# Cross attention: softmax sums copied straight from ACT's queue, half the broadcast, division and addition in separate groups

## Chip, cores and metric

One core of one Trainium2 chip runs the whole program. The metric is the device time of one execution in microseconds, lower is better. Before the change it was 2138.9 us, the median of 3 runs (2136.0 to 2139.07).

## The reference, cut to what matters

The program is a decoder of two layers, six stages in all. The change touches the second, a cross attention of 8 batches and 16 heads with 16 channels each, over 512 positions of target and source:

```
dot  = einsum('bhdt,bhds->bhts', q, k) / sqrt(16)
dot  = mask * dot - (1 - mask) * 1e6
amap = softmax(dot, axis=-1) * mask
out  = einsum('bhts,bhds->bhdt', amap, v)
x    = x + out
```

## The kernel before, in words

The function `cross_attend` works through 8 batches (numbered 0 to 7) of 4 groups (0 to 3), and a group is 4 heads. Every engine has its own loop over batches and groups, written in one `batch` function for each engine, and what orders them against each other are semaphores. The first batch is written out, then `by_batch` runs a hardware loop over pairs of batches (four batches on SP, six on the other engines), and the last batches are written out again.

PE does three things in a group: 16 score products of the group that is three ahead (`scores_for_max`, L895), from which DVE takes the negative maximum of each row (`maxima`, L969); 16 transposed score products of the group itself, in pairs (`scores`, L912), of which ACT takes the exponential in eight units of two (L1028, buffers for two units in PSUM); and the products of probabilities and values (`values`, L904). The values carry a column of ones for each head, so one row of the product is the sum of the softmax's denominators. ACT reads this product out of PSUM into `total` after the second unit of the next group (`read_out`, L1014). The first read-out of a batch waits until the residual of the batch two before has been added (`x_done`), because `total` has two buffers.

The maxima are transposed on PE (L880), read by ACT between the third and fourth unit (`read_max`, L1020), split into three bf16 parts by POOL and placed by three DMAs into rows of `q` (`place_max`, L1052 to L1068). PE needs them before it starts that group, two groups later than POOL places them.

At the end of a batch the four groups' sums must become an inverse on every row of `total`. This happens during the next batch:

- SP, in group 1 (`spread_sums`, L811 to L816): once the last read-out is done, four DMAs write the sum rows to DRAM; SP waits until they have landed, and one DMA loads them into `den`, spread over 128 partitions.
- DVE, after the maxima of group 2 (`inverse`, L974 and L976): reciprocal and product with the mask.
- SP, in group 3 (`spread_inverses`, L821 to L826): one DMA writes them to DRAM, SP waits, and four DMAs of 256 KB each broadcast a head's inverses over its 32 rows of `inv`.
- POOL, in group 3 after `place_max`: `divide` (L1074, a product with `inv`), then `add_residual` (L1080), which frees `total` and releases SP's store of x.
- SP, at the end of the batch: `store_x` (L807), a wait for it, `load_x` of the next batch (L802).

SP also loads the operands of the group that is six ahead, nine DMAs a group (`load`, L793 to L798). It issues all of this in the order of the program, so what stands behind a wait goes out only after it:

```python
load(b + ahead_b, ahead_g, (GROUPS * s + g + LOADED) % SLOTS)
...
if g == 1:
    spread_sums(b - 1, 1 - s)
if g == 3:
    spread_inverses(b - 1)
...
store_x(b - 1, 1 - s)
```

The sum row of head h in a group is partition 32 h + 16; the 16 rows ahead of it are the head's channels, and the 15 behind it are not used.

Of the kernel before, what the change touches and what calls it, by code (L numbers as in the profile page):

```python
# [22 lines left out]
BF16 = mybir.dt.bfloat16  # L23
# [686 lines left out]

def cross_attend(nc, x_in, mask_den, q_parts, k_parts, q_mask, k_mask, v_aug, max_rows, sums, inverses, ident_dram, x_out):

# [9 lines left out]
    with Stage(nc, "xatt") as st:  # L722
# [32 lines left out]
        out_read = st.sem("out_read")  # L755
        sums_stored = st.sem("sums_stored")
        sums_loaded = st.sem("sums_loaded")
# [26 lines left out]
        with nc.Block() as block:  # L784
            @block.sync
            def _(sp):
# [21 lines left out]

                def spread_sums(b, s):

                    sp.wait_ge(out_read, 1 + GROUPS * (b + 1))  # L811
                    for h in range(GROUP):
                        row = ROW_TILE * h + HD
                        sp.dma_start(sums[b, h:h + 1], total[s][row:row + 1].rearrange("p g t -> p (g t)")).then_inc(sums_stored, 16)
                    sp.wait_ge(sums_stored, 16 * GROUP * (b + 1))
                    sp.dma_start(den[:], sums[b].rearrange("h (j c) -> (h j) c", j=ROW_TILE)).then_inc(sums_loaded, 16)  # L816

                def spread_inverses(b):

                    sp.wait_ge(inv_done, b + 1)  # L820
                    sp.dma_start(inverses[b].rearrange("h (j c) -> (h j) c", j=ROW_TILE), den[:]).then_inc(inv_stored, 16)  # L821
                    sp.wait_ge(inv_stored, 16 * (b + 1))
                    sp.wait_ge(ratio_done, 1 + b)
                    sp.sem_inc(sp_seen, 1)
                    for h in range(GROUP):
                        sp.dma_start(inv[ROW_TILE * h:ROW_TILE * (h + 1)].rearrange("p g t -> p (g t)"),  # L826
                                     inverses[b, h:h + 1].to_broadcast([ROW_TILE, GROUPS * D])).then_inc(inv_loaded, 16)

                def batch(b, s, first):
                    known = isinstance(b, int)  # L830
                    for g in range(GROUPS):
                        n = GROUPS * b + g
                        ahead_b, ahead_g = (g + LOADED) // GROUPS, (g + LOADED) % GROUPS
                        if not known or GROUPS * b + g + LOADED < N_GROUPS:
                            if not first or g > 1:
                                sp.wait_ge(out_full, 2 + S_TILES * (n - 1))
                            load(b + ahead_b, ahead_g, (GROUPS * s + g + LOADED) % SLOTS)
                        if first:
                            continue
                        if g == 1:  # L840
                            spread_sums(b - 1, 1 - s)
                        if g == 3:
                            spread_inverses(b - 1)
# [8 lines left out]
                for n in range(LOADED):  # L852
                    sp.wait_ge(consts, n + 1)
                    load(n // GROUPS, n % GROUPS, n)
                sp.wait_ge(consts, SLOTS + 2)
                for s in range(2):
                    load_x(s, s)
                by_batch(sp, batch, 2)
                spread_sums(B - 1, 1)
                spread_inverses(B - 1)  # L860
# [99 lines left out]
            def _(dve):  # L960
# [11 lines left out]
                def inverse(b):  # L972
                    dve.wait_ge(sums_loaded, 16 * (b + 1))
                    nc.vector.reciprocal(den[:], den[:]).then_inc(den_step, 1)  # L974
# [4 lines left out]
                def batch(b, s, first):  # L979
                    for g in range(GROUPS):  # L980
                        if not isinstance(b, int) or GROUPS * b + g + AHEAD < N_GROUPS:
                            maxima(GROUPS * b + g + AHEAD, (g + AHEAD) % GROUPS)
                        if not first and g == 2:
                            inverse(b - 1)
# [18 lines left out]
            def _(act):  # L1003
# [6 lines left out]
                def read_out(b, s, g):  # L1010
                    act.wait_ge(out_full, 2 + S_TILES * (GROUPS * b + g + 1))
                    if g == 0:
                        act.wait_ge(x_done, b + 1)
                    nc.scalar.activation(total[s][:, g], out_ps[:], ACT.Copy).then_inc(out_read, 1)  # L1014

                def read_max(m, g):
# [26 lines left out]
            def _(pool):  # L1043
# [38 lines left out]
                def batch(b, s, first):  # L1082
                    for g in range(GROUPS):
                        m = GROUPS * b + g + AHEAD - 1
                        if not isinstance(b, int) or m < N_GROUPS:
                            place_max(m, g + AHEAD - 1, (GROUPS * s + g + AHEAD - 1) % SLOTS)
                        if not first and g == 3:
                            divide(b - 1, 1 - s)
                            add_residual(b - 1, 1 - s)
# [4 lines left out]
                for s in range(2):  # L1094
                    nc.gpsimd.memset(x[s][:], 0.0).then_inc(consts, 1)
                for m in range(AHEAD - 1):
                    place_max(m, m, m)
# [1021 lines left out]
def build(nc, a, out):  # L2119

    def scratch(name, shape, dt=F32):
# [8 lines left out]
    v_aug = scratch("v_aug", [B, GROUPS, P, S_TILES * GROUP * 2 * HD])  # L2130
    max_rows = scratch("max_rows", [2, GROUP * S_TILES, PARTS, P], BF16)
    cross_project(nc, x1, a["ctx"], a["mask"], a["mask_cols"], a["xattn_wq"], a["xattn_bq"], a["xattn_wk"], a["xattn_bk"],
                  a["xattn_wv"], a["xattn_bv"], q_parts, k_parts, q_mask, k_mask, v_aug)
    sums, inverses = (scratch(n, [B, GROUP, GROUPS * D]) for n in ("sums", "inverses"))
    cross_attend(nc, x1, a["mask_den"], q_parts, k_parts, q_mask, k_mask, v_aug, max_rows, sums, inverses, a["ident"], x2[0:N])

# [90 lines left out]
```

## Time and profile before

| | |
|---|---|
| median of 3 runs | 2138.9 us (2136.0 to 2139.07) |
| the profiled execution | 2134.3 us, its span 2132.6 us |
| PE busy over the span | 1793.9 us (84%) |
| DVE, ACT, POOL busy | 975.3, 650.6, 510.4 us |
| mean granted clock of PE | 0.915 |
| cross attention | from about 300 to 788 us of the span |

The span runs from the first to the last instruction; the device time of the same execution is 1.7 us longer. The busy shares are means over six stages with different limits, so they say little about this one. The chain that ended last reaches back only to 1600 us, into the last stage, so it does not show cross attention either; the timelines of single engines do. "Idle before" is the time in which an engine had nothing to run, with the instruction whose semaphore ended it. A row that has SPq or ACTq instead of an engine is an instruction of the engine's sequencer, here the issue of a DMA; its time is that of the issue and not that of the transfer.

### The profile page before, as it was taken

Reading aid. Unit: us, or ns where it says so; the run is one execution under the profiler, and the core shown is the slowest. Engines: PE = TensorE matmul, PEld = TensorE weight load, DVE = VectorE, ACT = ScalarE, POOL = GpSimd, SP = SyncE. Lnnn points to the kernel's source line nnn. Section 1 sums busy time; section 2 is a strip of 40 time slices with the busy share of each in tenths; the row PEclk is TensorE's granted clock in tenths of the full one; section 3 lists DMA queues with packets and bytes.
Section 4 is the critical chain, followed back from the end, with each engine's and each line's share of the span. In section 5 each row is a group of like instructions: output and inputs, shape, how many; then the busy total and the mean of one; then the engine's idle time right before and its main releaser. Section 6 shows DMA issues by size and latency. Waiting matters only on the chain. (4 is left out here: it accounts for less than half of the span.)

```text
span 2132.6 us, 38344 instructions
## 1 busy us (share of the span) xinstructions
PE 1793.9 (84%) x13228; PEld 1110.4 (52%) x13228; DVE 975.3 (46%) x1901; ACT 650.6 (31%) x1181; POOL 510.4 (24%) x599
## 2 busy tenths in 40 slices
PE   6985849998988814899966999987966998999987
PEld 5872412222222203687744777763432447888866
DVE  4576958886776525222212554444656111111111
ACT  3651414775655612322210111111220001222221
POOL 1002352243333311434430110110012002332332
PEclk9997967999999965899987999998997999999999
DMA  3005979465666448365543000003323106485662
GB/s 121 20 36 191 299 207 162 94 110 100 123 108 113 93 103 275 75 166 114 114 69 101 16 15 15 15 16 132 110 86 127 40 20 202 104 256 118 183 135 35
DMA packets 137763, 235.61 MB, mean 110 GB/s; under 512 B 23424, under 2 KB 69688, under 8 KB 136368
## 3 DMA queue, kind: packets, MB, share of 16 engines
q1 hardware_dynamic: 94096, 155.72, 28.2%
q0 software_dynamic: 24192, 53.46, 12.5%
q10 hardware_dynamic: 19392, 25.43, 3.3%
q8 instruction: 39, 0.64, 0.1%
q14 instruction: 44, 0.36, 0.1%
HBM read 166.43 MB, written 67.73 MB: 110 GB/s over the span
## 5 line engine op out<-in xcount | busy, mean ns | idle before, releaser
L1856 PEld LDWEIGHTS moe_gu_ps<-moe_xsT,moe_wgu 128*128 128x128 f32 (+1 forms) x3104 | 360.9, 188 | 45.2 <-issue 42.9
L1856 PE MATMUL moe_gu_ps<-moe_xsT,moe_wgu 128*128 128x128 f32 (+1 forms) x3104 | 363.6, 277 | 5.2 <-issue 3.8
L969 DVE TENSOR_REDUCE xatt_neg_max<-xatt_s_ps 128x1 f32<-128x512 f32 x512 | 319.6, 683 | 90.9 <-PE xatt_s_ps L895 90.5
L1028 ACT ACTIVATE xatt_probs<-xatt_s_ps 128x1024 f32<-128x1024 f32 x256 | 250.9, 1020 | 129.0 <-PE xatt_s_ps L912 128.8
L895 PE MATMUL xatt_s_ps<-xatt_k,xatt_q 102*128 102x512 bf16 x512 | 192.1, 415 | 59.8 <-DMA xatt_v<-v_aug 30.2
L1864 PE MATMUL moe_y_ps<-moe_wd,moe_act_t 128*128 128x512 f32 (+1 forms) x388 | 184.5, 607 | 15.1 <-DVE moe_act_t L2037 15.1
L1915 ACT ACTIVATE moe_gate<-moe_gu_ps 128x128 f32<-128x128 f32 (+1 forms) x194 | 53.6, 276 | 401.5 <-PE moe_gu_ps L1856 401.4
L2042 DVE TENSOR_SCALAR moe_y<-moe_y_ps,moe_slot_weight 128x512 f32 x77 | 57.8, 751 | 240.6 <-PE moe_y_ps L1864 128.2
L2037 DVE TENSOR_TENSOR moe_act_t<-moe_gate,moe_gu_ps 128x128 f32<-128x128 f32 (+1 forms) x194 | 54.9, 286 | 243.5 <-ACT moe_gate L1915 242.4
L895 PEld LDWEIGHTS xatt_s_ps<-xatt_k,xatt_q 102*128 102x128 bf16 x512 | 41.7, 99 | 226.9 <-DVE xatt_neg_max L969 139.2
L912 PE MATMUL xatt_s_ps<-xatt_q,xatt_k 105*128 105x512 bf16 x512 | 157.9, 392 | 2.0 <-ACT xatt_probs L1028 0.5
L904 PE MATMUL xatt_out_ps<-xatt_probs,xatt_v 128*32 128x512 f32 x1024 | 139.6, 618 | 6.9 <-ACT xatt_total L1014 6.2
L2073 POOL DMA_INDIRECT moe_ring<-moe_xn,moe_slot_token x92 | 89.9, 978 | 157.6 <-DVE moe_slot_row L2049 127.5
L1864 PEld LDWEIGHTS moe_y_ps<-moe_wd,moe_act_t 128*128 128x128 f32 (+1 forms) x388 | 69.0, 194 | 74.3 <-issue 40.4
L1810 PE MATMUL moe_gu_ps<-moe_ring,moe_wgu 128*128 (+3 forms) x192 | 87.3, 615 | 20.7 <-DVE moe_s_act L2025 19.1
L2086 POOL DMA_INDIRECT out<-moe_y,moe_slot_row x32 | 51.0, 1594 | 179.8 <-DVE moe_y L2042 100.7
L912 PEld LDWEIGHTS xatt_s_ps<-xatt_q,xatt_k 105*128 105x128 bf16 x512 | 49.4, 101 | 68.7 <-ACT xatt_probs L1028 15.1
L2086 POOL DMA_INDIRECT x<-moe_y,moe_slot_row x32 | 51.1, 1596 | 110.3 <-DMA x<-moe_y,moe_slot_row 100.2
L197 PE MATMUL moe_ln_xT_ps<-moe_ln_ident,moe_ln_xn 128*128 128x128 f32 x128 | 26.6, 375 | 59.8 <-DVE moe_ln_xn L168 53.9
L1810 PEld LDWEIGHTS moe_gu_ps<-moe_ring,moe_wgu 128*128 128x128 f32 (+1 forms) x192 | 35.9, 188 | 70.0 <-issue 50.9
L1904 ACT ACTIVATE moe_xs<-moe_ring 128x512 f32 (+1 forms) x81 | 50.4, 622 | 63.5 <-POOLq L2078 63.5
L1495 PE MATMUL cattn_s_ps<-cattn_xn,cattn_src 128*128 128x512 f32 x128 | 58.2, 610 | 12.1 <-DVE cattn_xn L1537 12.1
(248 smaller groups left out, 2503.3 us busy)
## 6 DMA issues: line engine op xcount, KB each, us to landing
moe_wd<-in_moe_w_down SPq DMA_DIRECT2D x24, 512.0 KB, 7.4
moe_wgu<-in_moe_w_gate SPq DMA_DIRECT2D x16, 704.0 KB, 4.7
moe_wgu<-in_moe_w_up SPq DMA_DIRECT2D x16, 704.0 KB, 7.1
v_aug<-xproj_v_out POOLq DMA_DIRECT2D x8, 1024.0 KB, 5.9
xatt_v<-v_aug SPq DMA_DIRECT2D x32, 256.0 KB
xatt_inv<-inverses SPq DMA_DIRECT2D x32, 256.0 KB, 4.4
moe_xn<-moe_ln_xn ACTq DMA_DIRECT2D x8, 1024.0 KB, 4.3
k_parts<-xproj_part ACTq DMA_DIRECT2D x16, 384.0 KB, 6.5
```

The costliest lines, as they stand in the source:

```text
L895: nc.tensor.matmul(s1_ps[:, s1_bank(g, job)], q[slot][0:MAX_ROW, h, t * P:(t + 1) * P], k[slot][0:MAX_ROW, h, :], start=True, stop=True).t ...
L904: mm = nc.tensor.matmul(out_ps[at, :], v[slot][:, t, at], probs[:, 2 * (t % 2) + h // 2, h % 2], start=(t == 0), stop=(t == S_TILES - 1), ...
L912: mm = nc.tensor.matmul(s2_ps[:, pair, r], k[slot][0:DEPTH, h, t * P:(t + 1) * P], q[slot][:, h, :], start=True, stop=True)
L969: nc.vector.tensor_reduce(neg_max[g % 2][:, j:j + 1], s1_ps[:, bank], AX.X, ALU.max, negate=True).then_inc(max_done, 1)
L1028: nc.scalar.activation(probs[:, u % 4], s2_ps[:, u % 2], ACT.Exp).then_inc(exp_done, 1)
L1495: mm = nc.tensor.matmul(s_ps[:, e], src[s][:, c, e * P:(e + 1) * P], xn[s][:, c], start=(c == 0), stop=(c == CC - 1))
L1810: mm = nc.tensor.matmul(gu_ps[0:size, 2 * (m % 2) + g], sgu[:, g, c, at:at + size], xT[:, c, bass.ds(b * BLK, BLK)], start=(c == 0), stop= ...
L1856: mm = nc.tensor.matmul(gu_ps[0:size, m, g * P:(g + 1) * P], wgu[s][:, g, c, at:at + size], xsT[:, c], start=(c == 0), stop=(c == DC - 1))
L1864: mm = nc.tensor.matmul(y_ps[:, 0], act_t[0:size, m], wd[s][0:size, m], start=(m == 0), stop=(m == FT - 1))
L2042: nc.vector.tensor_scalar(y[:, bass.ds((n & 1) * D, D)], y_ps[:, 0], slot_weight[:, bass.ds(n, 1)], None, ALU.mult).then_inc(y_done, 1)
L2073: pool.indirect_dma_start(ring[:, at:at + D], None, xn_rows[:, :], bass.IndirectOffsetOnAxis(ap=slot_token[:, n:n + 1], axis=0)).then_inc( ...
L2086: pool.indirect_dma_start(rows[:, :], bass.IndirectOffsetOnAxis(ap=index, axis=0), y[:, s * D:(s + 1) * D], None, compute_op=ALU.add).then ...
```

## The change

- The sums no longer go through DRAM. ACT issues four DMAs right after the last read-out of a batch, each from one row of `total` to 32 partitions of `den` (`read_out`). It first waits for its own read-out to be complete and for the inverses of the batch before to be stored, since `den` has one buffer. `spread_sums` and its call on SP are gone.
- DVE's `inverse` moves from group 2 to group 1, and waits for four DMAs.
- `spread_inverses` moves from group 3 to group 2, and each of its four broadcasts writes 16 rows in place of 32 (128 KB). POOL sets `inv` to zero once at the start, as the other rows are still read by the division; SP's first load of x waits for that too.
- POOL's `divide` moves to group 2; `add_residual` stays in group 3.

```diff
-                def spread_sums(b, s):
-
-                    sp.wait_ge(out_read, 1 + GROUPS * (b + 1))
-                    for h in range(GROUP):
-                        row = ROW_TILE * h + HD
-                        sp.dma_start(sums[b, h:h + 1], total[s][row:row + 1].rearrange("p g t -> p (g t)")).then_inc(sums_stored, 16)
-                    sp.wait_ge(sums_stored, 16 * GROUP * (b + 1))
-                    sp.dma_start(den[:], sums[b].rearrange("h (j c) -> (h j) c", j=ROW_TILE)).then_inc(sums_loaded, 16)
...
-                        sp.dma_start(inv[ROW_TILE * h:ROW_TILE * (h + 1)].rearrange("p g t -> p (g t)"),
-                                     inverses[b, h:h + 1].to_broadcast([ROW_TILE, GROUPS * D])).then_inc(inv_loaded, 16)
+                        sp.dma_start(inv[ROW_TILE * h:ROW_TILE * h + HD].rearrange("p g t -> p (g t)"),
+                                     inverses[b, h:h + 1].to_broadcast([HD, GROUPS * D])).then_inc(inv_loaded, 16)
...
-                        if g == 1:
-                            spread_sums(b - 1, 1 - s)
-                        if g == 3:
+                        if g == 2:
                             spread_inverses(b - 1)
...
-                sp.wait_ge(consts, SLOTS + 2)
+                sp.wait_ge(consts, SLOTS + 3)
...
-                spread_sums(B - 1, 1)
...
                 def inverse(b):
-                    dve.wait_ge(sums_loaded, 16 * (b + 1))
+                    dve.wait_ge(sums_loaded, 16 * GROUP * (b + 1))
...
-                        if not first and g == 2:
+                        if not first and g == 1:
                             inverse(b - 1)
...
                     nc.scalar.activation(total[s][:, g], out_ps[:], ACT.Copy).then_inc(out_read, 1)
+                    if g == GROUPS - 1:
+
+                        act.wait_ge(out_read, 1 + GROUPS * (b + 1))
+                        act.wait_ge(inv_stored, 16 * b)
+                        act.sem_inc(act_seen, 1)
+                        for h in range(GROUP):
+                            row = ROW_TILE * h + HD
+                            act.dma_start(den[ROW_TILE * h:ROW_TILE * (h + 1)],
+                                          total[s][row:row + 1].rearrange("p g (j c) -> p (g j) c", c=GROUPS * D // ROW_TILE)).then_inc(sums_loaded, 16)
...
+                        if not first and g == 2:
+                            divide(b - 1, 1 - s)
                         if not first and g == 3:
-                            divide(b - 1, 1 - s)
                             add_residual(b - 1, 1 - s)
...
+                nc.gpsimd.memset(inv[:], 0.0).then_inc(consts, 1)
```

How the instructions stand now, at three places. On SP, in batch 5 (written out, so that nothing of the loop's registers stands between), from the loads of group 1 on, before:

```order
L798 DMA xatt_v<-v_aug 128x512
L814 DMA sums<-xatt_total 1x2048 x4
L816 DMA xatt_den<-sums 128x64
L793 DMA xatt_q<-q_parts 48x2048
L794 DMA xatt_k<-k_parts 48x2048
L793 DMA xatt_q<-q_parts 32x2048
L794 DMA xatt_k<-k_parts 32x2048
L793 DMA xatt_q<-q_parts 16x2048
L794 DMA xatt_k<-k_parts 16x2048
L796 DMA xatt_q<-q_mask 6x4x512
L796 DMA xatt_k<-k_mask 6x4x512
L798 DMA xatt_v<-v_aug 128x512
```

After these the nine loads of group 3 come, then L821 (inverses), L826 (broadcast) and L807 (store of x). With the change, from the end of the loads of group 2:

```order
L812 DMA inverses<-xatt_den 128x64
L817 DMA xatt_inv<-inverses 16x2048 x4
L793 DMA xatt_q<-q_parts 48x2048
L794 DMA xatt_k<-k_parts 48x2048
L793 DMA xatt_q<-q_parts 32x2048
L794 DMA xatt_k<-k_parts 32x2048
L793 DMA xatt_q<-q_parts 16x2048
L794 DMA xatt_k<-k_parts 16x2048
L796 DMA xatt_q<-q_mask 6x4x512
L796 DMA xatt_k<-k_mask 6x4x512
L798 DMA xatt_v<-v_aug 128x512
L807 DMA x<-xatt_x 16x4x512 x4
```

The inverses and their broadcast stand behind three groups' loads in place of four, and the sums have left the queue.

On ACT, inside the loop, behind the last read-out of a batch (the ALU rows set up waits), before:

```order
L1014 ACTIVATE xatt_total<-xatt_out_ps 128x512
L1026 REGISTER_ALU
L1027 REGISTER_ALU
L1028 ACTIVATE xatt_probs<-xatt_s_ps 128x1024
L1018 REGISTER_ALU
L1019 REGISTER_ALU
L1020 ACTIVATE xatt_m_full<-xatt_s_ps 16x128
```

and with the change:

```order
L1002 ACTIVATE xatt_total<-xatt_out_ps 128x512
L1005 REGISTER_ALU
L1006 REGISTER_ALU
L1010 DMA xatt_den<-xatt_total 32x1x64 x4
L1023 REGISTER_ALU
L1024 REGISTER_ALU
L1025 ACTIVATE xatt_probs<-xatt_s_ps 128x1024
L1015 REGISTER_ALU
L1016 REGISTER_ALU
L1017 ACTIVATE xatt_m_full<-xatt_s_ps 16x128
```

Two waits and four DMAs now stand between the read-out and the third unit's exponential, in the first group of each batch from 1 to 7.

On POOL, inside the loop, at the end of a batch, before:

```order
L1059 TENSOR_TENSOR xatt_m_part<-xatt_m_res,xatt_m_part 16x128
L1064 REGISTER_ALU
L1068 DMA xatt_q<-xatt_m_part 1x16x128 x3
L1072 REGISTER_ALU
L1074 TENSOR_TENSOR xatt_total<-xatt_total,xatt_inv 128x2048
L1077 REGISTER_ALU
L1078 REGISTER_ALU
L1080 TENSOR_TENSOR xatt_x<-xatt_x,xatt_total 128x2048
```

and with the change:

```order
L1071 TENSOR_TENSOR xatt_total<-xatt_total,xatt_inv 128x2048
L1046 REGISTER_ALU
L1049 CAST xatt_m_part<-xatt_m_full 16x128
L1050 ISA
L1051 TENSOR_TENSOR xatt_m_res<-xatt_m_full,xatt_m_part 16x128
L1052 REGISTER_ALU
L1054 CAST xatt_m_part<-xatt_m_res 16x128
L1055 REGISTER_ALU
L1056 TENSOR_TENSOR xatt_m_part<-xatt_m_res,xatt_m_part 16x128
L1061 REGISTER_ALU
L1065 DMA xatt_q<-xatt_m_part 1x16x128 x3
L1074 REGISTER_ALU
```

The addition (L1077) follows. The split and the three placing DMAs of group 3 now stand behind the division and ahead of the addition.

## Rows read from the trace of the kernel before

**Rows 1.** 60 us stretches: PE, PEld, DVE, ACT, POOL busy, clock, DMA, GB/s.

```profile
380.00:440.00 60.00, 59.44 (x332) 17.75 (x329) 51.14 (x84) 43.32 (x52) 18.92 (x36) 1.00 0.45 95
...
500.00:560.00 60.00, 49.83 (x243) 14.01 (x243) 38.32 (x62) 32.11 (x38) 19.43 (x31) 0.86 0.62 111
```

**Rows 2.** DVE timeline: start, length, instruction, count, [idle before <- releaser].

```profile
426.05 0.54 DVE L974 RECIPROCAL xatt_den<-xatt_den 128x64 f32<-128x64 f32 x1
...
473.45 0.54 DVE L974 RECIPROCAL xatt_den<-xatt_den 128x64 f32<-128x64 f32 x1
...
534.35 0.55 DVE L974 RECIPROCAL xatt_den<-xatt_den 128x64 f32<-128x64 f32 x1 [7.08 <-DMA xatt_den<-sums]
...
730.39 1.29 DVE L969 TENSOR_REDUCE xatt_neg_max<-xatt_s_ps 128x1 f32<-128x512 f32 x2 [0.36 <-PE xatt_s_ps L895]
```

**Rows 3.** PE timeline, the same wait in batch 3.

```profile
536.01 0.61 PE L895 MATMUL xatt_s_ps<-xatt_k,xatt_q 102*128 102x512 bf16 x1 [6.69 <-DVE xatt_neg_max L969]
```

**Rows 4.** ACT timeline, the read-out ahead of it, batch 3.

```profile
503.10 0.60 ACT L1014 ACTIVATE xatt_total<-xatt_out_ps 128x512 f32<-128x512 f32 x1 [4.44 <-POOL xatt_x L1080]
```

**Rows 5.** SP timeline, one turn, loads L793 to L798 left out but the first.

```profile
564.33 2.68 SPq L807 DMA_DIRECT2D x<-xatt_x  x4
...
572.71 0.33 SPq L793 DMA_DIRECT2D xatt_q<-q_parts  x1
...
581.62 1.52 SPq L814 DMA_DIRECT2D sums<-xatt_total  x4
589.25 0.38 SPq L816 DMA_DIRECT2D xatt_den<-sums  x1
...
598.44 0.38 SPq L821 DMA_DIRECT2D inverses<-xatt_den  x1
604.77 1.73 SPq L826 DMA_DIRECT2D xatt_inv<-inverses  x4
621.11 2.68 SPq L807 DMA_DIRECT2D x<-xatt_x  x4
```

**Rows 6.** POOL timeline, the end of the same turn.

```profile
611.69 4.52 POOL L1074 TENSOR_TENSOR xatt_total<-xatt_total,xatt_inv 128x2048 f32<-128x2048 f32 x1 [12.32 <-DMA xatt_inv<-inverses]
616.42 4.53 POOL L1080 TENSOR_TENSOR xatt_x<-xatt_x,xatt_total 128x2048 f32<-128x2048 f32 x1 [0.20 <-POOL xatt_total L1074]
620.89 0.28 POOL L1052 CAST xatt_m_part<-xatt_m_full 16x128 bf16<-16x128 f32 x1
...
624.68 0.28 POOL L1052 CAST xatt_m_part<-xatt_m_full 16x128 bf16<-16x128 f32 x1
```

**Rows 7.** DMA issues of POOL's line L1068.

```profile
DMA to landing us min/median/max: 1.5/4.2/13.1
```

**Rows 8.** ACT's DMA issues at the start of cross attention.

```profile
299.52 6.28 ACTq L1006 DMA_DIRECT2D xatt_m_den<-in_mask_den  x16
```

**Rows 9.** ACT timeline, the third and fourth unit of a group.

```profile
416.67 1.02 ACT L1028 ACTIVATE xatt_probs<-xatt_s_ps 128x1024 f32<-128x1024 f32 x1 [0.34 <-PE xatt_s_ps L912]
...
417.75 1.00 ACT L1028 ACTIVATE xatt_probs<-xatt_s_ps 128x1024 f32<-128x1024 f32 x1
```

**Rows 10.** PE timeline, the same group.

```profile
419.84 0.59 PE L912 MATMUL xatt_s_ps<-xatt_q,xatt_k 105*128 105x512 bf16 x2
```

**Rows 11.** ACT timeline, the last read-out.

```profile
757.91 0.60 ACT L1014 ACTIVATE xatt_total<-xatt_out_ps 128x512 f32<-128x512 f32 x1 [1.19 <-PE xatt_out_ps L904]
```

**Rows 12.** DVE timeline after the last batch.

```profile
766.72 0.55 DVE L974 RECIPROCAL xatt_den<-xatt_den 128x64 f32<-128x64 f32 x1 [27.50 <-DMA xatt_den<-sums]
...
776.27 2.50 DVE L996 TENSOR_TENSOR xatt_total<-xatt_total,xatt_inv 128x512 f32<-128x512 f32 x4 [8.74 <-DMA xatt_inv<-inverses]
```

**Rows 13.** The view of DMA issues: KB each, us from issue to landing.

```profile
xatt_den<-sums SPq DMA_DIRECT2D x8, 32.0 KB, 1.8
```

**Rows 14.** SP timeline after the last batch.

```profile
769.13 1.74 SPq L826 DMA_DIRECT2D xatt_inv<-inverses  x4
```

**Rows 15.** Groups by line, POOL's memset of x: count, busy us, mean ns.

```profile
L1095 POOL MEMSET xatt_x<- 128x2048 f32 x2 | 3.6, 1810 | 0.1
```

More of the change, by code:

```diff
@@ L708, in _, with cross_attend @@
                     act.wait_ge(p_stored[t], 1 + 16 * B)
-def cross_attend(nc, x_in, mask_den, q_parts, k_parts, q_mask, k_mask, v_aug, max_rows, sums, inverses, ident_dram, x_out):
+def cross_attend(nc, x_in, mask_den, q_parts, k_parts, q_mask, k_mask, v_aug, inverses, ident_dram, x_out):
     AHEAD = 3
@@ L755, in cross_attend @@
         out_read = st.sem("out_read")
-        sums_stored = st.sem("sums_stored")
+        act_seen = st.sem("act_seen")
         sums_loaded = st.sem("sums_loaded")
@@ L2130, in build @@
     v_aug = scratch("v_aug", [B, GROUPS, P, S_TILES * GROUP * 2 * HD])
-    max_rows = scratch("max_rows", [2, GROUP * S_TILES, PARTS, P], BF16)
     cross_project(nc, x1, a["ctx"], a["mask"], a["mask_cols"], a["xattn_wq"], a["xattn_bq"], a["xattn_wk"], a["xattn_bk"],
                   a["xattn_wv"], a["xattn_bv"], q_parts, k_parts, q_mask, k_mask, v_aug)
-    sums, inverses = (scratch(n, [B, GROUP, GROUPS * D]) for n in ("sums", "inverses"))
-    cross_attend(nc, x1, a["mask_den"], q_parts, k_parts, q_mask, k_mask, v_aug, max_rows, sums, inverses, a["ident"], x2[0:N])
+    inverses = scratch("inverses", [B, GROUP, GROUPS * D])
+    cross_attend(nc, x1, a["mask_den"], q_parts, k_parts, q_mask, k_mask, v_aug, inverses, a["ident"], x2[0:N])
     def mixture(name, order, x, x_in, bias, shared, rows, prefetch=None):
```

## The prediction, made before the changed kernel ran

> **What bounds the kernel now.** I read first the busy time by stretch, then the timelines of DVE, PE and ACT in cross attention for where a batch loses time, then SP's and POOL's for what is late. Batches are numbered 0 to 7, and a group is a quarter of one.
>
> The early stretch is full: PE is busy 59.44 of 60 us at a granted clock of 1.00. A later one has 49.83 of 60 at 0.86 [rows 1]. PE can therefore do more than it is given. DVE says how much. Its reciprocal stands once in each batch, at the same place. From the first to the second it is 47.40 us, so a group takes 11.85 us when nothing waits. The third has 7.08 us of idle time before it that the load of the sums ended [rows 2]. DVE takes its work in order, so behind this wait stand the maxima of the next group. PE runs out of score banks and stands 6.69 us [rows 3]. Earlier in the same batch ACT's read-out of the first group waited 4.44 us for POOL's addition of the batch before the last [rows 4]. These two waits come from one loop, and it runs through SP.
>
> One turn of it [rows 5, 6]: store x and load the next x, 8.4 us (564.33 to 572.71); the loads of two groups, 8.9 (to 581.62); the four sums out and the wait for their landing, 7.6 (to 589.25); the load of the sums and two more groups' loads, 9.2 (to 598.44); the inverses out, 6.3 (to 604.77); the broadcast until POOL starts to divide, 6.9 (to 611.69); division 4.7, addition 4.5, and x can be stored again at 621.11. Sum 56.8 us against PE's 47.4. SP's waits are on the path because it issues everything in order: a group's loads stand behind the wait for the sums, and the inverses behind two groups' loads.
>
> What the loop costs in all: the reciprocal at 426.05 ends the third group of batch 1, and the last maximum (731.68, end of the last row) ends the first group of batch 7. That is 22 groups, 260.7 us at 11.85. It took 305.6. **44.9 us are lost there.**
>
> **The change, part by part.** *Sums.* The store, the wait and the load leave SP's loop (7.6 + 0.4 us). The four direct copies are issued by ACT after its last read-out, some 3.7 us into the batch (the second unit of eight in its first group, 3.0, and 0.6 for the read-out). With 1.6 us of issue and even the worst landing of a copy on a queue other than SP's, 13.1 us [rows 7], they are there at 18.4 us. DVE now asks at the end of the second group, 23.7. No wait is left there in the forecast.
>
> *Inverse and broadcast a group earlier.* The inverses go out behind three groups' loads instead of four, which takes 4.5 us (half of 8.9) out of the loop.
>
> *Half the broadcast.* 16 rows of 32 for each head, so between nothing and half of the 6.9 us. I take 1.8: the issue of 1.73 stays, since there are still four DMAs, and about a third of the rest goes, as part of it is fixed. The Trainium skill (DMA: Bandwidth & Descriptors, Anatomy of one DMA) puts one DMA at 2.0 us plus its bytes at 436 GB/s, by which the 0.5 MB saved would be an estimated 1.2 us and the sum below 0.6 lower; no run here splits the two parts.
>
> *Division in the third, addition in the fourth group.* Between them POOL now splits the fourth group's maxima and places them, 3.8 us a time when they are back to back (620.89 to 624.68) [rows 6]. If POOL is late this adds 3.8 us to the loop; if it is not, it waits there anyhow. I count it in full.
>
> The new turn: 8.4 + 13.4 (three groups' loads) + 6.3 + 5.1 + 4.7 + 3.8 + 4.7 = 46.4 us, with bounds of 42.6 (no placing in the loop) to 48.2 (no gain from the half broadcast); 44.7 if the broadcast is halved in full. That is under PE's batch, so PE sets the pace again, and what comes back is the whole 44.9, the slow restarts at the lower clock (the 0.86 above) with it. The margin is thin, but the loop may be late before it costs: the addition that batch 3 needed missed its date by 4.4 us [rows 4], and a turn is now 10.4 us shorter.
>
> *ACT's four issues.* This is the price. ACT issues 16 DMAs in 6.28 us, 0.39 each [rows 8]. Four take 1.6 us, and the wait for its own read-out comes ahead of them; no row has it, and I take 0.15 us, about a tenth of the issues. The read-out ended 0.34 us before the third unit's exponential at 416.67, so that moves to 418.1; the fourth, which follows it by 1.08, moves from 417.75 to 419.2 and ends at 420.2 [rows 9]. PE starts the sixth unit's scores, which overwrite the fourth's bank, at 419.84 [rows 10], so it waits 0.4 us and for the signal; I take 0.6. Seven batches have a group behind these issues: **4.2 us**, between nothing and the whole 1.7 us each (12).
>
> *After the last batch.* The last read-out ends at 758.51 [rows 11] and the reciprocal starts at 766.72 [rows 12]: 8.2 us for a store and a load. Direct: 0.15 + 1.6 of issue + 1.8 of landing (the load of the same 32 KB took that) [rows 13], 3.6 to 4.0. That gives 4.3, with bounds of 0 and 6.6 (only the issue stays). The broadcast from 769.13 [rows 14] to DVE's first product at 776.27 [rows 12] is 7.1 us, and half of it gives the same 1.8. Together **6.1 us**, on the path, since nothing else runs there.
>
> *At nothing:* the memset of inv on POOL, behind those of x at the start of the stage, ahead of the first maxima that POOL can split; without that cover it costs one such memset, 1.8 us [rows 15]. DVE's two small operations only change places.
>
> Sum: 44.9 + 6.1 - 4.2 = 46.8 us. The profiled execution took 2134.3 (span 2132.6 and 1.7 around it), which would become 2087.5; it lies 4.6 under the median of 2138.9 and 1.7 under the lowest run. Against the median: **2092**.
>
> **The rivals.** *The loop stays a little longer than PE's batch.* If the inverses, now behind three groups' loads back to back, land as slowly as the sums did (7.6 instead of 6.3) and the broadcast gains nothing, a turn is 49.5 against 48.0 (47.4 + 0.6 for ACT). The delay grows by 1.5 us a turn and late batches wait again, each with some 2 us of restart at the lower clock: about three of 4 us, 2104. For it: the thin margin. Against: the slack above.
>
> *ACT's issues are free.* If the four go out in no more than the 0.34 us that ACT has idle there, the 4.2 us fall away: 2088. The row of 0.39 each speaks against it. The Trainium skill (DMA: Bandwidth & Descriptors, Anatomy of one DMA) puts the sequencer's dispatch of a DMA at about 50 ns, which would be this case.
>
> *Division ahead of the fourth group's maxima* (slower). POOL takes its work in order. A division that waits for the broadcast holds back the placing of the maxima, which PE needs at the second group of the next batch, 59.2 us after its batch's start. Less 3.8 of placing, 4.2 of landing [rows 7] and 4.7 of division, the broadcast must be there by 46 us. My chain puts it at 23.7 + 1.0 + 6.3 + 5.1 = 36. If the landings stretch, because three groups' loads run ahead of them, by as much as the change takes out, the turn stays 56.8, placing makes it 60.6, and five batches lose 3.8 more: with ACT's 4.2 and less the 6.1, 2156. Against it: no landing in the rows is longer than 13.1 us, and 10 us more would have to come in each batch.
>
> *The copies come late* (the change does not do what it says). If ACT's copies took over 18 us to land among SP's loads, DVE would wait in the second group as it now waits in the third, and only the tail would be won: 2133 to 2137. DMA engines are busy 0.62 of the time in the slow stretch [rows 1], which leaves room, and 13.1 was the longest landing on another queue.
>
> **How the numbers follow.** A measurement of this kernel can tell about 0.2% (4 us) from no change. Forecast 0.68, free issues 0.10, the longer loop 0.11, division in the way 0.06, late copies 0.05. Faster: 0.68 + 0.10 + 0.11 and 0.02 of the last, 0.91. Within 0.2%: 0.03, the rest of the last. Slower: 0.06. The range holds the forecast, free issues and the longer loop. Its low end has ACT's issues free (4), the tail at its better bound (4) and 2 for the runs' spread: 2082. Its high end has ACT at its bound (8 more) and three residual waits at the forecast's ACT price (12), not both in full: 2108.
>
> **What would show it.** Right: the reciprocals lie 47.4 to 48.5 us apart in batches 1 to 6, without idle time before them; PE's clock is 1.00 through the stage; ACT's first read-out does not wait for POOL; ACT shows four issues of 0.3 to 0.5 us and PE a wait of about half a microsecond behind them; the last reciprocal comes 4 us after the last read-out. Wrong: DVE idle before the reciprocal in the second group, POOL's division after 46 us of its batch with PE waiting for the placed maxima, or ACT's issues at 1 us each and more.

## The result, and the profile after

The changed kernel takes 2114.4 us (median of 4 runs, 2113.8 to 2115.7) against 2139.0 of the kernel before beside it (2136.0 to 2140.9): ratio 0.9887, 95% interval 0.987 to 0.9904. It is faster by 24.6 us, where 46.8 were forecast, and 2114 lies outside the range. By the profiled executions (2134.3 and 2114.4) it is 19.9.

Where it sits in the stage: from the first exponential to the last read-out it was 413.8 us (344.1 to 757.91 [rows 11]) and is 398.8 (345.7 to 744.47): 15.0 gained, where 44.9 less 4.2 were forecast. From the last read-out to the first product of the division it was 18.4 ([rows 11, 12]) and is 13.5 (744.47 to 757.92): 4.9 gained of 6.1.

The windows of 60 us (columns as in [rows 1]) show a PE that is still not full:

```profile
440.00:500.00 60.00, 54.58 (x297) 16.01 (x293) 45.71 (x75) 37.11 (x45) 22.63 (x31) 0.97 0.69 112
500.00:560.00 60.00, 55.87 (x293) 16.29 (x293) 45.74 (x74) 39.57 (x47) 23.50 (x37) 0.94 0.75 120
```

DVE's timeline tells where. The reciprocals have no idle time before them any more, so the wait of 7.08 us [rows 2] is gone; but they are 51.9 us apart instead of 47.4 (53.3 once, from batch 4 to 5), and in each batch DVE idles once for PE:

```profile
417.89 0.54 DVE L962 RECIPROCAL xatt_den<-xatt_den 128x64 f32<-128x64 f32 x1
...
449.42 2.48 DVE L957 TENSOR_REDUCE xatt_neg_max<-xatt_s_ps 128x1 f32<-128x512 f32 x4 [3.60 <-PE xatt_s_ps L883]
...
469.85 0.54 DVE L962 RECIPROCAL xatt_den<-xatt_den 128x64 f32<-128x64 f32 x1
...
501.24 1.89 DVE L957 TENSOR_REDUCE xatt_neg_max<-xatt_s_ps 128x1 f32<-128x512 f32 x3 [3.48 <-PE xatt_s_ps L883]
...
521.71 0.54 DVE L962 RECIPROCAL xatt_den<-xatt_den 128x64 f32<-128x64 f32 x1
```

ACT's timeline ahead of that place, then PE's:

```profile
443.01 0.60 ACT L1002 ACTIVATE xatt_total<-xatt_out_ps 128x512 f32<-128x512 f32 x1
443.80 3.79 ACTq L1010 DMA_DIRECT2D xatt_den<-xatt_total  x4
447.77 1.02 ACT L1025 ACTIVATE xatt_probs<-xatt_s_ps 128x1024 f32<-128x1024 f32 x1 [4.16 <-issue]
```

```profile
445.02 1.06 PE L892 MATMUL xatt_out_ps<-xatt_probs,xatt_v 128*32 128x512 f32 x8
448.99 0.61 PE L883 MATMUL xatt_s_ps<-xatt_k,xatt_q 102*128 102x512 bf16 x2 [2.91 <-ACT xatt_m_full L1017]
...
451.02 1.93 PE L892 MATMUL xatt_out_ps<-xatt_probs,xatt_v 128*32 128x512 f32 x8
```

The read-out itself waits for nothing, where it waited 4.44 us for POOL [rows 4]. Behind it the four copies occupy ACT's sequencer for 3.79 us, and the third unit's exponential starts after 4.16 us without work for ACT. PE stands 2.91 us (the row names the reading of the maxima, L1017, the last of the semaphores, which stands behind that exponential on ACT). After the wait eight products take 1.93 us instead of 1.06: PE runs at the lower of its two clocks (1.2 and 2.4 GHz) for a while (the granted clock from 449.0 to 452.9 us is 0.70), and the wait costs 4.5 us in all.

The issues one by one, from the view of line L1010 (32 of them):

```profile
L1010 ACTq DMA_DIRECT2D xatt_den<-xatt_total x32: 514/614/1361, 394.7 to 747.0; - x32
```

In the set above they take 0.54, 1.2, 1.36 and 0.61 us, in the next batch 0.54, 1.11, 1.32 and 0.61. SP issues the store of x at the same time:

```profile
442.17 2.66 SPq L807 DMA_DIRECT2D x<-xatt_x  x4
...
470.92 0.38 SPq L812 DMA_DIRECT2D inverses<-xatt_den  x1
473.73 1.87 SPq L817 DMA_DIRECT2D xatt_inv<-inverses  x4
494.13 2.66 SPq L807 DMA_DIRECT2D x<-xatt_x  x4
```

This is no accident of one batch. POOL's addition stands behind the placing of the fourth group's maxima:

```profile
437.46 4.55 POOL L1077 TENSOR_TENSOR xatt_x<-xatt_x,xatt_total 128x2048 f32<-128x2048 f32 x1
```

It ends at 442.01 and releases the store, 1.0 us ahead of ACT's last read-out at 443.01. In batch 1, where no store of x is due yet, the same four issues take 2.56 us.

### The profile page after: what moved, and what is told of

Same layout as the page of the kernel before. It is cut to its first block and busy times, and to the rows that moved or that the text cites. A ratio compares the mean times of both kernels' runs of the same rounds, so it can differ in the third digit from the quotient of the medians.

```text
span 2112.5 us, 38329 instructions
## 1 busy us (share of the span) xinstructions
PE 1795.8 (85%) x13228; PEld 1111.6 (53%) x13228; DVE 974.4 (46%) x1901; ACT 652.2 (31%) x1181; POOL 512.9 (24%) x600
## 5 line engine op out<-in xcount | busy, mean ns | idle before, releaser
L197 PE MATMUL moe_ln_xT_ps<-moe_ln_ident,moe_ln_xn 128*128 128x128 f32 x128 | 30.7, 420 | 53.5 <-DVE moe_ln_xn L168 50.1
```

## The experiments

Theory 1: the missing time is ACT's pause for the four issues, and SP's loop is as short as forecast. Theory 2: the loop is still longer than PE's batch. All ratios are to the kernel before, on the same chip; the runs stand on three chips, on which that kernel took 2133.0 to 2138.8 us, so runs are compared by ratio where they differ by only a few us.

**No copies.**

```diff
-                        for h in range(GROUP):
...
-                            act.dma_start(den[ROW_TILE * h:ROW_TILE * (h + 1)],
...
-                    dve.wait_ge(sums_loaded, 16 * GROUP * (b + 1))
+                    dve.wait_ge(out_read, 1 + GROUPS * (b + 1))
```

> The changed kernel without ACT's four copies of the sums; den holds ones at the start and DVE inverts it in place, so the softmax denominators are left out of the output. Theory 1 (the shortfall is ACT's pause for its four issues): PE's wait of 2.9 us behind them and the slow restart go away, the reciprocals come 47.4 to 48 us apart instead of 51.9, PE's clock is 1.00 through the middle of cross attention, and the time is 26 to 30 us under the changed kernel's 2114.4, about 2086. Theory 2 (SP's loop, with the placing of the maxima between division and addition, is still longer than PE's batch): the reciprocals stay about 51.9 us apart and the time stays within 4 us of 2114, less nothing but the tail.

Measured: 2075.2 us (0.9711, 0.969 to 0.9733). Later stages get other data, so only cross attention is read from it. Reciprocals at 415.88, 463.26, 510.65: 47.4 apart, as PE allows. One gap of 4.08 us remains, behind batch 5. The next stage's first load, at 788.04 in the kernel before and 769.81 in the changed one, comes at 741.10. So without the issues the loop's 44.9 us are there but for that one gap: theory 1 for the missing time. SP's loop is not as short as forecast, though: its stores of x are issued at 440.12, 490.22, 541.83 and 592.97, 50.1 to 51.6 us apart, and this reaches PE only at the gap.

**The four copies issued by POOL**, in the first group behind its placing of maxima.

```diff
-                        for h in range(GROUP):
...
-                            act.dma_start(den[ROW_TILE * h:ROW_TILE * (h + 1)],
...
+                        if not first and g == 0:
+                            spread_sums(b - 1, 1 - s)
```

> The same four copies, issued by POOL after it has placed the maxima of a batch's first group. POOL issues its own small DMAs at 0.50 us each, so 2 us of POOL, which was idle 7 to 10 us in each group. Theory 1: ACT's pause is gone, reciprocals 47.4 to 48 us apart, time 2086 to 2094 (the tail may lose 1 us on POOL). Theory 2: within 4 us of 2114. If the copies land too late for DVE at the end of the second group (they are issued some 9 to 11 us into the batch and have 12 us to land), DVE shows idle time before its reciprocal.

Measured: 2088.8 us (0.9772, 0.9748 to 0.9796). Five reciprocals stand 47.4 apart, and PE's clock is 1.00 up to 620 us. POOL takes 0.50 us for an issue and has the time. This is the change without its price on ACT: the profiled execution took 2089.1, where the prediction's sum without its 4.2 us for ACT is 2083.3. Most of what is between is the gap behind batch 5, some 4.6 us, which is here too. Its rows, from the timelines of SP, POOL, ACT and DVE, show the chain that the prediction had as its slower rival:

```profile
614.12 0.43 SPq L812 DMA_DIRECT2D inverses<-xatt_den  x1
...
624.37 1.73 SPq L817 DMA_DIRECT2D xatt_inv<-inverses  x4
...
630.78 4.52 POOL L1072 TENSOR_TENSOR xatt_total<-xatt_total,xatt_inv 128x2048 f32<-128x2048 f32 x1 [16.90 <-DMA xatt_inv<-inverses]
...
635.25 0.28 POOL L1041 CAST xatt_m_part<-xatt_m_full 16x128 bf16<-16x128 f32 x1
...
637.00 0.27 ACT L1009 ACTIVATE xatt_m_full<-xatt_s_ps 16x128 f32<-16x128 f32 x1 [3.67 <-POOL xatt_m_part L1048]
...
637.97 1.29 DVE L958 TENSOR_REDUCE xatt_neg_max<-xatt_s_ps 128x1 f32<-128x512 f32 x2 [3.80 <-PE xatt_s_ps L884]
```

The inverses need 10.25 us until the broadcast can go out, the division starts late, the fourth group's maxima stand behind it on POOL, ACT cannot read the next ones, and PE runs out of banks.

**One copy at a time on ACT**, after units 4, 6 and 8 of the first group and unit 4 of the second.

```diff
+                            if not first and (g, u) in ((0, 3), (0, 5), (0, 7), (1, 3)):
+                                at = ((0, 3), (0, 5), (0, 7), (1, 3)).index((g, u))
...
+                                spread_row(1 - s, at)
```

> The same four copies on ACT, one behind each of the fourth, sixth and eighth unit of the first group and one behind the fourth of the second, where ACT is idle 0.9 to 1.1 us anyway. Theory 1 with issues of 0.6 us: each hides in the idle time, reciprocals 47.4 to 48.5 apart, time 2087 to 2096. If an issue takes 1.2 us wherever it stands, about 0.3 us each shows, 4 x 7 x 0.3 = 8 us: about 2096 to 2100. Theory 2: within 4 us of 2114. The last copy has some 6 us to land; where it lands later DVE waits before the reciprocal.

Measured: 2092.5 us (0.9799, 0.978 to 0.9817), reciprocals 47.4 apart up to batch 4; then two gaps (2.20 and 4.67 us), both behind a division that waited for the broadcast (15.5 and 17.8 us). The issues take 0.51 us (0.509 to 0.638), and in the four batches before the first gap PE waits behind none of them. Two of them, at 443.14 and 493.13, fall 3.0 and 2.3 us behind the start of a store of x on SP (440.15 and 490.82) and take 0.51 us all the same. The same 32 issues on the same engine cost next to nothing when they do not stand in a row.

**Four issues of each form on an idle ACT**, added after the last batch: a row to a row of DRAM, a row to 32 partitions, 32 partitions to 32, and 32 partitions to a row of DRAM.

```diff
+                    act.dma_start(probe[h:h + 1], total[0][HD:HD + 1].rearrange("p g t -> p (g t)")).then_inc(probed, 16)
...
+                    act.dma_start(probe_sb[ROW_TILE:2 * ROW_TILE, h], total[0][0:ROW_TILE, 0, 0:64]).then_inc(probed, 16)
...
```

> The changed kernel with 16 DMAs more on ACT after the last batch's copies, four of each of four forms: one row of 8 KB from SBUF to DRAM; one row of SBUF to 32 partitions of SBUF (the copies' form); 32 partitions to 32 partitions of SBUF; 32 partitions of SBUF to one row in DRAM. If the form makes the issue dear, the second shows 0.6 us each and the others 0.3 to 0.4. If issues on ACT cost 0.6 whatever the form, all four do; if it is contention with SP's queue, which has little to issue then, all show 0.3 to 0.4 except the copies themselves.

Measured, ACT's timeline (the copies of the kernel first, then the four forms in this order):

```profile
748.76 2.44 ACTq L1012 DMA_DIRECT2D xatt_den<-xatt_total  x4
751.33 1.25 ACTq L1043 DMA_DIRECT2D probe<-xatt_total  x4
752.62 2.43 ACTq L1045 DMA_DIRECT2D xatt_probe_sb<-xatt_total  x4
755.08 2.54 ACTq L1047 DMA_DIRECT2D xatt_probe_sb<-xatt_total  x4
757.66 3.01 ACTq L1049 DMA_DIRECT2D probe<-xatt_total  x4
```

Among these four forms a copy that touches 32 partitions on either side takes 0.61 to 0.75 us to issue, one from a single row to a single row 0.31. The 0.39 of [rows 8] was another form. Four are 2.44 us, not 3.79: the form explains 0.9 of the 2.2 us that were not foreseen, and something else the rest.

**No overlap with the store of x.** SP holds its store until ACT has issued the four.

```diff
+                        act.sem_inc(issued, 1)
...
+                            sp.wait_ge(issued, b + 1)
                         store_x(b - 1, 1 - s)
```

> SP's store of x waits until ACT has issued its four copies, so the two sets of issues no longer overlap. Theory 1a (each copy takes 0.51 to 0.61 us to issue by its form, and the issues of 1.2 to 1.36 us are those that meet SP's issues): no issue over 0.7 us in batches 2 to 6, ACT's gap 2.5 to 2.8 us instead of 3.7 to 4.2, PE's wait under 2 instead of 2.9, reciprocals 50.5 to 51.0 us apart instead of 51.9, 2104 to 2109 us in all. Theory 1b (the long issues have another cause): gaps and spacing as in the changed kernel, 2113 to 2116.

Measured: 2094.9 us (0.9807, 0.9776 to 0.9838), better than expected. ACT's and PE's timelines:

```profile
444.23 2.45 ACTq L1015 DMA_DIRECT2D xatt_den<-xatt_total  x4
446.94 1.02 ACT L1031 ACTIVATE xatt_probs<-xatt_s_ps 128x1024 f32<-128x1024 f32 x1 [2.90 <-PE xatt_out_ps L897]
```

```profile
448.17 0.60 PE L888 MATMUL xatt_s_ps<-xatt_k,xatt_q 102*128 102x512 bf16 x2 [1.64 <-ACT xatt_m_full L1023]
...
450.01 1.06 PE L897 MATMUL xatt_out_ps<-xatt_probs,xatt_v 128*32 128x512 f32 x8
```

No issue is over 0.642 us, and the reciprocals are 49.1 apart (expected 50.5 to 51.0). The expectation counted 1.3 us less pause as 1.3 us a batch; it is 2.8, as PE's wait is now 1.64 us and the products behind it run at 1.06 us, the full clock (1.00 in every window from 440 us on). So the meeting with the store of x is shown to cost 2.8 us a batch: 1.3 by longer issues, and about 1.5 by the lower clock after the longer wait. PE's rows show the latter: from the end of its wait to the start of the second set of eight products it takes 6.3 us in the changed kernel (448.99 to 455.25) and 4.7 here (448.17 to 452.85).

**Two copies on ACT, two on POOL.**

```diff
-                        for h in range(GROUP):
+                        for h in range(2):
...
+                    for h in range(2, GROUP):
+                        row = ROW_TILE * h + HD
+                        pool.dma_start(den[ROW_TILE * h:ROW_TILE * (h + 1)],
...
```

> Two of the four copies stay on ACT, two go to POOL. Theory 1 (what is lost is the issue time beyond the about 1.1 us that PE's banks cover): a gap of 1.2 to 2.0 us on ACT, reciprocals 48.0 to 49.3 us apart, 2092 to 2102 us. Rival (the pause has a fixed price, as the wait for the own read-out and the restart of PE at the lower clock): spacing over 50 us, 2106 or more.

Measured: 2082.7 us (0.975, 0.9721 to 0.9779), better than the 2092 to 2102 expected, and the rival is out. The two issues, from ACT's timeline:

```profile
442.63 1.75 ACTq L1014 DMA_DIRECT2D xatt_den<-xatt_total  x2
...
538.79 1.16 ACTq L1014 DMA_DIRECT2D xatt_den<-xatt_total  x2
```

They take 1.75 us in the first batch that meets the store (its second issue 1.21), 1.25 in the next, which meets only the store's beginning, and 1.16 in the later ones, where the store comes after them. Then PE waits

```profile
541.37 0.60 PE L885 MATMUL xatt_s_ps<-xatt_k,xatt_q 102*128 102x512 bf16 x2 [0.27 <-ACT xatt_m_full L1021]
```

that little, or 0.86 us after the longer pair. The reciprocals are 47.7 to 48.3 apart. With the other runs this is a series: issues of 0.57 us (a run below) lose nothing a batch, 1.16 lose 0.35, 1.75 lose 0.9, 2.45 lose 1.7, 3.79 lose 4.5. Up to 2.45 the loss is the time of the issues less 0.8 us; at 3.79 that would be 3.0, and the other 1.5 are the lower clock.

**The division later.** POOL's copies, and the division back behind the fourth group's placing.

```diff
-                        if not first and g == 2:
-                            divide(b - 1, 1 - s)
                         if not first and g == 3:
+                            divide(b - 1, 1 - s)
                             add_residual(b - 1, 1 - s)
```

> The four copies on POOL, and the division back behind the fourth group's placing; inverse and broadcast stay a group earlier. Theory (the one stall of 4.6 us in batch 5 comes from the division that stands ahead of the fourth group's maxima and waits for a late broadcast): all reciprocals of batches 1 to 6 are 47.4 us apart, 2084 us, some 4.5 below the run with POOL's copies alone. Rival (the late broadcast only moves the stall): a gap of 4 to 5 us stays, 2088 to 2090.

Measured: 2083.9 us (0.9754, 0.9723 to 0.9784). Six reciprocals from 418.62 to 655.60 are 47.4 apart, without a gap. In batch 5 the broadcast is late again (the inverses need 11.0 us, 610.35 to 621.40), but nothing stands behind the division that PE needs:

```profile
626.24 1.48 POOL L1057 DMA_DIRECT2D xatt_q<-xatt_m_part  x3 [0.57 <-POOL xatt_m_part L1048]
628.08 4.54 POOL L1072 TENSOR_TENSOR xatt_total<-xatt_total,xatt_inv 128x2048 f32<-128x2048 f32 x1 [0.36 <-DMA xatt_inv<-inverses]
```

So the last gap was the division ahead of the maxima, and that part of the change was a loss: of the gap's 4.6 us by the traces, while the ratios of the two runs differ by less than their intervals.

**Groups as before.** POOL's copies and the half broadcast, but inverse, broadcast and division a group later, as in the kernel before.

```diff
-                        if not first and g == 1:
+                        if not first and g == 2:
                             inverse(b - 1)
...
-                        if g == 2:
+                        if g == 3:
                             spread_inverses(b - 1)
```

> The four copies on POOL and the halved broadcast, but inverse in the third, broadcast, division and addition in the fourth group, as in the kernel before. By the prediction's own working SP's turn is then 8.4 + 17.9 + 6.3 + 5.1 + 4.7 + 4.5 = 46.9 us, under PE's 47.4: reciprocals 47.4 us apart, 2083 to 2089. Rival (a group earlier is what the loop needs, since four groups' loads ahead of the inverses make them land late): ACT's first read-out waits for POOL again, spacing 48 to 50 us in the later batches, 2093 to 2105.

Measured: 2097.1 us (0.9819, 0.9782 to 0.9855). The expectation by the prediction's own terms failed, and the time lies where the rival had it. SP's timeline:

```profile
551.72 2.68 SPq L807 DMA_DIRECT2D x<-xatt_x  x4
...
577.60 0.38 SPq L812 DMA_DIRECT2D inverses<-xatt_den  x1
588.37 1.88 SPq L817 DMA_DIRECT2D xatt_inv<-inverses  x4
603.98 2.68 SPq L807 DMA_DIRECT2D x<-xatt_x  x4
```

A turn is 52.3 us, not 46.9: the inverses take 10.8 us to the broadcast and not 6.3 [rows 5], and PE waits again (DVE's gaps of 3.30, 6.33 and 4.16 us). The move by a group is worth 13 us here.

**One store and one load on ACT**, through DRAM, in two places.

```diff
+                        act.dma_start(sums[b], total[s][HD:P:ROW_TILE].rearrange("p g t -> p (g t)")).then_inc(sums_stored, 16)
...
+                            if not first and g == 0 and u == 7:
+                                load_sums(b - 1)
```

> ACT issues one store of the four rows to DRAM behind its last read-out, and one load of them after the eighth unit of the same group: two issues in two places instead of four in one. Theory 1 (PE's banks cover a pause of about 1.1 us, so each of the two is free): a gap of 0.4 to 1.0 us on ACT, no wait of PE behind it, reciprocals 47.4 to 47.6 us apart, the one stall in batch 5 stays, 2 us more after the last batch, 2089 to 2093 us. Rival (an issue that meets SP's store of x takes 1.2 us and more by itself): spacing 48 to 49, 2094 to 2102.

Measured: 2092.6 us (0.9792, 0.9767 to 0.9816), reciprocals 47.4 apart but for the gap behind batch 5 (2.97 us). ACT:

```profile
443.19 0.57 ACTq L1008 DMA_DIRECT2D sums<-xatt_total  x1
443.96 1.02 ACT L1028 ACTIVATE xatt_probs<-xatt_s_ps 128x1024 f32<-128x1024 f32 x1 [1.00 <-PE xatt_s_ps L902]
```

PE does not wait behind it. SP's store of x was being issued here too (441.51, 2.67 us), and this single issue took 0.57 us all the same. This alone says little, since in the changed kernel the first of the four, at the same distance from the store, takes only 0.54. With the two single issues of the run with one copy at a time it says more: in these rows the store slows issues that stand directly behind another one, and without the store issues in a row take 0.61. By what, stays open.

**The copies issued by SP**, in the first group.

```diff
+                        if g == 0:
+                            spread_sums(b - 1, 1 - s)
```

> SP issues the four copies in the first group and waits for no landing. ACT's pause is gone, but SP's turn grows by four issues of 0.6 us, and SP stands until the last read-out, 3.7 us into the batch. Theory (the turn has little slack left; the inverses took 9 to 11 us to land in the run with a later division): ACT's first read-out or the fourth group's maxima wait in some batches, reciprocals 48 to 50 us apart, 2092 to 2105 us. Rival (2.4 us more are hidden): spacing 47.4, 2084 to 2090.

Measured: 2102.7 us (0.9832, 0.9805 to 0.9858), reciprocals 50 to 53 apart from the third on. DVE waits for the copies, which SP reaches only at 509.56:

```profile
514.34 0.55 DVE L973 RECIPROCAL xatt_den<-xatt_den 128x64 f32<-128x64 f32 x1 [3.59 <-DMA xatt_den<-xatt_total]
```

The time is as expected, but the spacing is longer (48 to 50 was expected), and the wait is in another place: it is the copies that are late, and not ACT's read-out or the fourth group's maxima. In this place SP has no slack to give.

**The full broadcast**, beside the run with the later division.

```diff
-                        sp.dma_start(inv[ROW_TILE * h:ROW_TILE * h + HD].rearrange("p g t -> p (g t)"),
-                                     inverses[b, h:h + 1].to_broadcast([HD, GROUPS * D])).then_inc(inv_loaded, 16)
+                        sp.dma_start(inv[ROW_TILE * h:ROW_TILE * (h + 1)].rearrange("p g t -> p (g t)"),
+                                     inverses[b, h:h + 1].to_broadcast([ROW_TILE, GROUPS * D])).then_inc(inv_loaded, 16)
```

> As the run with a later division, but the broadcast writes all 32 rows of each head again. If the prediction's 1.8 us for the halving holds: from the last batch's broadcast to the first product 8.0 us instead of 6.3, and in the loop POOL's division, which then did not wait, starts 0 to 2 us later; 2086 to 2090. If the halving is worth 0.5 us or less: 6.8 us at the end, 2083 to 2086.

Measured: 2085.0 us (0.9754, 0.973 to 0.9778), the same. After the last batch, SP and DVE of this run:

```profile
720.10 1.73 SPq L817 DMA_DIRECT2D xatt_inv<-inverses  x4
727.25 2.50 DVE L985 TENSOR_TENSOR xatt_total<-xatt_total,xatt_inv 128x512 f32<-128x512 f32 x4 [8.73 <-DMA xatt_inv<-inverses]
```

7.15 us; with the half broadcast it is 6.28 (724.24 to 730.52). The halving is worth 0.9 us there, between the two sizes expected, and nothing in the loop.

**The last batch's copies split** between ACT and SP, the rest as in the run with the later division.

```diff
-                spread_sums(B - 1, 1)
+                last_sums(sp, (2, 3), sp_seen)
```

> As the run with a later division, but the last batch's four copies are issued two by ACT and two by SP instead of by POOL. Theory: from the end of the last read-out to the last reciprocal 3.0 us (0.2, two issues of 0.6, 1.8 of landing) instead of 3.4; all else alike, 2082 to 2085 us. Rival (the two engines' issues slow each other as SP's store of x slowed ACT's): issues of 1.2 us and more, 4 us and later.

Measured: 2084.5 us (0.9751, 0.9731 to 0.9771). From the end of the last read-out (717.94) to the reciprocal (721.02) it is 3.1 us, as expected, with issues of 0.58 to 0.65 us on SP and 0.64 to 0.84 on ACT. In the total it cannot be told from the run with the later division. This run, the one with the later division and the one with two copies on each engine, all at 0.975 of the kernel before, beat both kernels.

## Why the prediction was wrong, step by step

**What bounds the kernel, and the 44.9 us in SP's loop: right, with a turn that was mis-sized (below).** With the issues off ACT the batches are 47.4 us apart, but for one gap. In the changed kernel too SP and POOL are no longer late: the read-out does not wait for POOL, and the division waited 14.9 us in seven batches, which held nobody up.

**ACT's four issues: the step that failed.** It priced an issue at 0.39 us, taken from loads of another form, and came to a pause of 1.75 us, 0.6 us for PE, and 1.7 as the most that a batch could lose. Measured: 0.61 by the form, 0.95 on average where the store of x is in progress, 3.79 for the four, 2.91 of PE's wait and 4.5 lost. The cover was nearly right: the prediction took a loss of 0.6 us from a pause of 1.75, and the two-copy run lost 0.9 with issues of 1.75. The price was not, and two things had no term at all: the store of x that the shorter loop lets fall on the same moment, and the lower clock behind a long wait. In the books: from the second group of batch 1 to the last maximum DVE took 300.3 us (417.98 to 718.24), for 23 groups that need 272.6, so 27.7 are lost; 2.1 more ahead of that (from the first exponential at 345.68 to 417.89 it took 72.2 us, against 70.1 to the same place before). That is 29.9, unrounded, and not 4.2: 25.7 of the 26.9 us that are missing by the profiled executions. The other 1.2 are the tail.

The upper bound was the worst mistake. It was worked out from the issue time of the same row, so it could not hold the case where that row was the wrong one. By the form alone (1.7 us in seven batches, 12 us) the prediction's own sum would give an estimated 2100, inside the range.

**The tail: 4.9 of 6.1.** From the read-out's end to the reciprocal 3.9 us, as forecast (4.3 gained). From the reciprocal on 0.6 came instead of 1.8; the halving itself is 0.9.

**Inverse and broadcast a group earlier: needed, by other numbers.** The prediction let the inverses land in 6.3 us, as they did in a kernel that stood still a good part of the time. At full pace it is 9 to 11 us (517.31 to 526.33, 610.35 to 621.40 in the run with the later division). So the turn with the change's order is not 46.4 us, as the prediction had it, but 50.4 to 51.2 (SP's stores of x at 440.94, 491.37, 542.08 and 593.30 in the run with POOL's copies), over PE's 47.4; without the move it is 52. That nearly all of the 44.9 us came back nevertheless is in part luck: each turn is 3 to 4 us longer than PE's batch, and with eight batches that reaches PE only once.

**The rivals.** Free issues: out. By the Trainium skill (DMA: Bandwidth & Descriptors, Anatomy of one DMA) the sequencer's dispatch is about 50 ns, in a section on DMAs that GpSimd issues. ACT's rows show 0.31 to 1.36 us for an issue of its own, in which it runs nothing else. The Trainium skill (DMA: Bandwidth & Descriptors, Issuing engines are not separate DMA queues) says that issuing from several engines saves only the time to initiate a DMA, "usually small relative to the DMA itself"; here the four issues take 2.45 us without the store and a landing 1.9 (median of the run without the overlap), and moving them from ACT to POOL is worth some 25 us (2114.4 against 2088.8). The longer loop: true of the turn, not of the price; it costs one stall of some 4.6 us once PE runs at its pace, and is hidden in the changed kernel because PE is slower. Division ahead of the fourth group's maxima: that stall is this mechanism, in one batch instead of five. Late copies: out, they landed in 1.8 to 5.2 us.

**The signs named:** PE's clock is 0.94 to 0.97 and not 1.00, the reciprocals 51.9 apart and not 47.4 to 48.5; "issues at 1 us each and more" was named as the sign of a wrong prediction, and in the middle of each set they are.

## What to carry to other kernels

Price the issue of a DMA as work of the engine that issues it, from a row of the same form on both sides (the number of partitions alone does not tell: in the run with one store and one load, four rows of DRAM to 128 partitions took 0.34 to 0.40 us), and look up which other queue is at work at that moment; when a loop is made shorter, its other steps move, and may now meet. Compare the pause with what the next engine's buffers cover: here, by the series above, 0.8 us a batch, so four single issues, two in a row, or four on a queue with time (POOL) are nearly free, and four in a row are not. Durations of landings taken from a kernel that waits can be too short for the one that no longer does: here 6.3 us became 9 to 11.

## What was not expected of the hardware

- The issue time goes by the form: four in a row on an otherwise idle ACT take 1.25 us from one row to one row of DRAM, 2.43 from one row to 32 partitions, 3.01 from 32 partitions to a row of DRAM.
- Two of the four issues on ACT, the second and third, grow from 0.61 to 1.2 and 1.36 us while SP's store of x is in progress. The last of these starts at 445.58, when SP's own issues are over (442.17 to 444.83); a store of x takes 2.6 to 4.4 us from an issue to its landing, so its data can still be under way. Single issues 1.7 to 3.0 us behind the start of a store are not slowed (0.51 to 0.57). Which resource they share was not tried.
- PE's wait of 1.64 us left the products behind it at full clock (1.06 us for eight, granted clock 1.00 from 448 to 455 us), one of 2.91 us did not (1.93). The length of the wait alone does not tell which: in batch 1 PE waited 1.68 us in the changed kernel and stayed at 1.00 (398 to 402 us), and 1.74 in the run without the overlap, with 0.58 behind it (397 to 401). The Trainium skill (TensorE: Matmul & The Clock Gate, HAM oscillation) describes that gaps between bursts of products throw the engine back to half rate; the rows behind 1.74 and 2.91 us agree.
